# Offset-attention constants prepared two stages earlier, expert dispatch in groups of eight sequences, and TensorE one tile ahead in the sorted rows

## The diff under test

The mask of the score biases is made on GpSimd in the choosing stage. The constants' 13 loads and VectorE's preparation of them stand at the start of the expert stage, in tiles that stay on the chip, and the offset attention has neither. Dispatch runs in 8 groups of eight sequences: each expert has a region of its own in the DRAM list, so a group's slots are known from the counts of the groups before it, and its 8 scatters are issued then. Only the tile behind each expert's last row is filled with empty rows, once the counts are known, and a table of first rows tells the top-1 stage where each tile begins. ScalarE now normalises straight into the rows. In the top-1 stage TensorE's order in a tile's turn is first product of tile i, transposes of tile i+1, second product of tile i-1, with four buffers for the weights in place of two.

```diff
+REGION = N + TILE
+EMPTY_TILE = E * REGION
+SPARE = EMPTY_TILE + TILE
...
-        self.slot_rows = self.dram("slot_rows", [NTILES * TILE + (128 - L) * B, ROW])
+        self.slot_rows = self.dram("slot_rows", [SPARE + (128 - L) * B, ROW])
         self.tile_expert = self.sb("tile_expert", [1, NTILES], I32)
+        self.tile_row = self.sb("tile_row", [1, NTILES], I32)
...
+            pool.memset(offset_bias[:], 0.0).then_inc(bias_masked, 1)
+            pool.wait_ge(bias_masked, 1)
+            for c in range(NCH - 1):
+                pool.affine_select(out=offset_bias[:, c, :], in_=offset_bias[:, c, :], compare_op=ALU.is_ge, fill=-1e30,
+                                   base=NH * (CHUNK * c - OFF_LOCAL), pattern=[[NH, L]],
+                                   channel_multiplier=1).then_inc(bias_masked, 1)
+            for i in range(1, LAST):
+                rows, far = slice(32 * i, 32 * i + 32), OFFS[CHUNK * (NCH - 1) + i]
+                pool.wait_ge(bias_masked, NCH - 1 + i)
+                pool.affine_select(out=offset_bias[rows, NCH - 1, :], in_=offset_bias[rows, NCH - 1, :],
+                                   compare_op=ALU.is_ge, fill=-1e30, base=-far, pattern=[[1, L]],
+                                   channel_multiplier=0).then_inc(bias_masked, 1)
+            pool.wait_ge(bias_masked, NCH + LAST - 1)
...
         @block.scalar
         def _(act):
+            for dst, src in ((T.o_w_qk[:], t["o_wqkv"][:, 0:2 * D].rearrange("d (j e) -> d j e", j=2)),
...
+                act.dma_start(dst, src).then_inc(offset_in, 16)
+            with nc.allow_non_contiguous_dma(reason="384 elements"):
+                act.dma_start(biases[:, 3, :], bass.AP(t["o_bqk"].tensor, 0, [[0, 3], [2, D]])
+                             ).then_inc(offset_in, 16)
+
             def gelus(w, p, s):
...
+            def prepare_offsets():
+
+                dve.memset(T.o_sum_w[:], 0.0).then_inc(o_zeroed, 1)
+                dve.memset(T.o_bias_rows[:], 0.0).then_inc(o_zeroed, 1)
+                dve.memset(T.o_ones_rows[:], 0.0).then_inc(o_zeroed, 1)
+                dve.wait_ge(o_zeroed, 3)
+                dve.memset(T.o_ones_rows[0:3, :], 1.0).then_inc(o_zeroed, 1)
+                dve.wait_ge(offset_in, 16 * 13)
+                dve.tensor_copy(part[0][:], biases[:]).then_inc(o_split, 1)
+                dve.wait_ge(o_split, 1)
+                dve.tensor_scalar(bias_acc[:], part[0][:], T.ident[0:3, 0:1], None, ALU.mult).then_inc(o_split, 1)
...
+                dve.tensor_copy(T.o_bias_rows[0:3], bias_acc[:]).then_inc(o_split, 1)
+
+                dve.tensor_scalar(bias_col[:], cosines[:], amp[:, 0:1], None, ALU.mult).then_inc(o_biased, 1)
+                dve.tensor_scalar(shift[:], shift[:], 1.0, DH ** -0.5, ALU.add, ALU.mult).then_inc(o_scaled, 1)
+                dve.tensor_scalar(T.o_w_out[:], w_out[:], gain[:, 0:1], 0.5, ALU.mult, ALU.mult).then_inc(o_scaled, 1)
+                dve.wait_ge(o_scaled, 2)
...
+                dve.wait_ge(o_biased, 2)
+                dve.tensor_tensor(T.offset_bias[:], T.offset_bias[:], over(bias_col[:], L, 2), ALU.add
+                                  ).then_inc(o_biased, 1)
+
+            prepare_offsets()
             dve.wait_ge(biases_in, 32)
...
+        w_qk, w_vg, w_out_scaled, b_qk = T.o_w_qk, T.o_w_vg, T.o_w_out, T.o_b_qk
+        bias_rows, ones_rows, sum_w, bias = T.o_bias_rows, T.o_ones_rows, T.o_sum_w, T.offset_bias
...
-            pool.wait_ge(bias_steps, 1)
-            for c in range(NCH - 1):
...
-            pool.wait_ge(masked, NCH - 1 + LAST - 1)
             rstd_of(0)
             rstd_of(1)
             pool.memset(dense[0][:], 0.0).then_inc(first_cleared, 1)
-            pool.wait_ge(cleared, 2)
+            pool.wait_ge(cleared, 3)
...
-            pe.wait_ge(weights_in, 16 * 13)
-            pe.wait_ge(scaled, 7)
-            pe.wait_ge(split, 8)
...
-            for dst, src in ((w_qk[:], t["o_wqkv"][:, 0:2 * D].rearrange("d (j e) -> d j e", j=2)),
...
-                act.dma_start(dst, src).then_inc(weights_in, 16)
-            with nc.allow_non_contiguous_dma(reason="384 elements"):
-                act.dma_start(biases[:, 3, :], bass.AP(t["o_bqk"].tensor, 0, [[0, 3], [2, D]])
-                             ).then_inc(weights_in, 16)
-            act.wait_ge(weights_in, 16 * 13)
-            act.wait_ge(cleared, 2)
+            act.wait_ge(cleared, 3)
...
-                dve.memset(v_ones[i][:], 1.0)
-            dve.memset(sum_w[:], 0.0)
-            dve.memset(bias[:], 0.0).then_inc(bias_steps, 1)
-            dve.memset(bias_rows[:], 0.0).then_inc(zero_rows, 1)
-            dve.memset(ones_rows[:], 0.0).then_inc(zero_rows, 1)
-            dve.wait_ge(zero_rows, 2)
-            dve.memset(ones_rows[0:3, :], 1.0).then_inc(cleared, 1)
+                dve.memset(v_ones[i][:], 1.0).then_inc(cleared, 1)
+
             def moments(g):
...
+                if at_least(g, 1):
+                    T.wait_alone(dve, shift_done, g)
                 for b in range(GB):
                     dve.bn_stats(stats[:, b, :], T.H[:, g * GB + b, :]).then_inc(stats_done, 1)
                 T.wait_alone(dve, stats_done, GB * (g + 1))
-                if at_least(g, 1):
-                    T.wait_alone(dve, shift_done, g)
                 for b in range(GB):
                     dve.bn_aggr(mv[:, b, :], stats[:, b, :]).then_inc(mv_done, 1)
...
             moments(0)
-            dve.wait_ge(weights_in, 16 * 13)
-
-            dve.tensor_copy(part[0][:], biases[:]).then_inc(split, 1)
-            dve.wait_ge(split, 1)
-            dve.tensor_scalar(bias_acc[:], part[0][:], T.ident[0:3, 0:1], None, ALU.mult).then_inc(split, 1)
...
-            dve.tensor_tensor(bias_col[:], bias_col[:], pos_bias[:], ALU.add).then_inc(bias_steps, 1)
-            dve.wait_ge(bias_steps, 3)
-            dve.wait_ge(masked, NCH - 1 + LAST - 1)
-            dve.tensor_tensor(bias[:], bias[:], over(bias_col[:], L, 2), ALU.add).then_inc(bias_steps, 1)
             moments(1)
```

Dispatch:

```diff
+            sp.wait_ge(consts, 10)
             sp.dma_start(rows[L:128], over(empty[0:128 - L, :], B)).then_inc(padded, 16)
-            sp.dma_start(T.slot_rows[0:NTILES * TILE, :].rearrange("(i n) c -> n i c", n=128),
-                         over(empty[:], NTILES * TILE // 128)).then_inc(emptied, 16)
+            sp.dma_start(T.slot_rows[EMPTY_TILE:EMPTY_TILE + TILE, :].rearrange("(i n) c -> n i c", n=128),
+                         over(empty[:], TILE // 128)).then_inc(emptied, 16)
             sp.dma_start(T.experts[:], t["m_pack"]).then_inc(experts_in, 16)
             sp.dma_start(T.expert_b2[:], t["m_b2"].rearrange("e d -> (e d)").partition_broadcast(128)
                          ).then_inc(experts_in, 16)
-            sp.wait_ge(emptied, 16)
+            sp.wait_ge(ends_done, 1)
+            for e in range(E):
+                row = sp.value_load(end_row[0:1, e:e + 1], min_val=e * REGION, max_val=e * REGION + N)
+                sp.dma_start(T.slot_rows[bass.ds(row, TILE), :].rearrange("(i n) c -> n i c", n=128),
+                             over(empty[:], TILE // 128)).then_inc(emptied, 16)
+            sp.wait_ge(emptied, 16 * (E + 1))
...
+            def rstd_of(w):
+                pool.wait_ge(mv_done, WB * (w + 1))
+                if w >= 1:
+                    pool.wait_ge(z_done, w)
+                pool.tensor_tensor(var_eps[:], mv[:, :, 1], eps[:], ALU.add).then_inc(eps_added, 1)
+                pool.tensor_scalar(neg_mean[:], mv[:, :, 0], -1.0, None, ALU.mult).then_inc(negated, 1)
+                pool.wait_ge(eps_added, w + 1)
+                pool.tensor_tensor(rstd[:], var_eps[:], neg_half[:], ALU.pow).then_inc(rstd_done, 1)
+                pool.wait_ge(rstd_done, w + 1)
+                pool.wait_ge(negated, w + 1)
+                pool.tensor_tensor(shift_by[:], neg_mean[:], rstd[:], ALU.mult).then_inc(shift_done, 1)
+
+            def dispatch(w):
+                pool.wait_ge(h_copied, w + 1)
+                pool.wait_ge(score_done, w + 1)
+                pool.wait_ge(slot_done, w + 1)
+                if w == 0:
+                    pool.wait_ge(consts, 11)
+                    pool.wait_ge(padded, 16)
+                for b in range(w * WB, (w + 1) * WB):
+                    pool.indirect_dma_start(out=T.slot_rows,
+                                            out_offset=bass.IndirectOffsetOnAxis(ap=slot[:, b:b + 1], axis=0),
+                                            in_=rows[:, b, :], in_offset=None).then_inc(dispatched, 16)
+
+            rstd_of(0)
             pool.iota(rows[0:L, :, 2 * D:2 * D + 1].bitcast(I32), pattern=[[L, B], [0, 1]], base=0,
                       channel_multiplier=1).then_inc(consts, 1)
...
-            pool.wait_ge(h_copied, NG)
-            pool.wait_ge(score_done, 1)
-            pool.wait_ge(slot_done, 1)
-            pool.wait_ge(consts, 9)
-            pool.wait_ge(emptied, 16)
-
-            pool.wait_ge(z_copied, NG)
```

(246 more changed lines are left out.)

390 lines of the change are left out of this document (149 added, 241 removed).

## What the kernel has to compute

```python
def _L1_ffn_ref(x, Wg, bg, W1, b1, W2, b2):
    ...
    xf = x.reshape(-1, d)
    logits = xf @ Wg + bg
    scores = jax.nn.softmax(logits, axis=-1)
    top_s, top_i = jax.lax.top_k(scores, 1)
    idx = top_i[:, 0]
    sc = top_s[:, 0]
    ...
    for e in range(n_experts):
        h = jax.nn.relu(xf @ W1[e] + b1[e]) @ W2[e] + b2[e]
        out = jnp.where((idx == e)[:, None], h, out)
    out = out * sc[:, None]
    return out.reshape(b, s, d)
h = _L0_tok_ref(x, ...)
h = h + _L0_attn_ref(_layernorm(h, axis=-1), ...)
h = h + _L0_ffn_ref(_layernorm(h, axis=-1), ...)
h = h + _L1_attn_ref(_layernorm(h, axis=-1), ...)
h = h + _L1_ffn_ref(_layernorm(h, axis=-1), ...)
```

## Baseline

| what | value |
|---|---|
| median of 3 runs | 1656.04 us (1655.61 to 1658.26) |
| profiled execution, its own time | 1656.05 us |
| its span in the trace | 1654.2 us |
| PE, DVE, ACT, POOL busy | 65%, 52%, 35%, 60% of the span |
| choosing ends, expert stage's first gather | 618 us |
| expert stage's last scatter, offset attention's first work | 834 us, 839 us |
| dispatch's first work, its last scatter | 1295 us, 1443 us |
| top-1 stage | 1451 us to the end |

### Profiler output for the unedited kernel

One profiled execution on the slowest core, in us unless ns is written; L12 is line 12 of the kernel. 1 busy time (PEld: TensorE's weight loads), 2 busy tenths in 40 slices (PEclk: granted clock), 3 DMA queues, 4 the chain that ended last, 5 costly groups with the idle time before them and its releaser, 6 DMA issues. The chain is left out here.

```text
span 1654.2 us, 29655 instructions
## 1 busy us (share of the span) xinstructions
PE 1070.1 (65%) x8133; PEld 705.3 (43%) x8133; DVE 856.1 (52%) x2249; ACT 580.3 (35%) x1838; POOL 1000.1 (60%) x928
## 2 busy tenths in 40 slices
PE   5448888886711117675517999999995750078885
PEld 4315555554211115453402554555453550067775
DVE  4736666666867972111135766776672670023332
ACT  2239898984100113121102333333321330034442
POOL 4947777774300557777749988988880327624443
PEclk9769999998755558787857999999998655589998
DMA  3120000001600104333360444444344562223321
GB/s 69 37 93 13 0 0 0 0 1 31 174 8 0 7 3 98 69 50 68 31 116 11 85 84 71 74 79 85 61 83 81 165 214 106 96 75 85 82 83 31
DMA packets 167674, 104.12 MB, mean 63 GB/s; under 512 B 99449, under 2 KB 160133, under 8 KB 166468
## 3 DMA queue, kind: packets, MB, share of 16 engines
q1 hardware_dynamic: 148885, 81.87, 22.2%
q0 software_dynamic: 16896, 21.23, 6.3%
q10 hardware_dynamic: 1839, 0.36, 0.1%
HBM read 53.95 MB, written 50.41 MB: 63 GB/s over the span
## 5 line engine op out<-in xcount | busy, mean ns | idle before, releaser
L1847 POOL TENSOR_TENSOR oa_prod_pool<-oa_q,oa_k 128x1680 f32<-128x1680 f32 (+7 forms) x128 | 297.5, 2365 | 54.1 <-ACT oa_q L2083 41.6
L701 ACT ACTIVATE at_probs<-at_p_s,at_neg_top 125x125 f32<-125x125 f32 x512 | 178.8, 382 | 37.5 <-DVE at_neg_top L769 37.4
L505 POOL TENSOR_TENSOR at_probs<-at_probs,at_inv_sum 125x500 f32<-125x500 f32 x128 | 127.8, 1019 | 57.5 <-DVE at_inv_sum L774 57.5
L2679 POOL DMA_INDIRECT out_dram<-tp_result,tp_token x80 | 79.8, 998 | 123.3 <-DVE tp_result L2772 111.1
L2190 DVE TENSOR_TENSOR oa_prod_dve<-oa_p_q,oa_k 128x1728 f32<-128x1728 f32 (+1 forms) x64 | 127.8, 2003 | 8.6 <-ACT oa_k L2090 8.6
L1457 POOL DMA_INDIRECT h_rows<-ec_y,ec_rows_out x64 | 100.6, 1572 | 24.3 <-issue 22.9
L1950 PE MATMUL oa_p_zk<-oa_dense,oa_v_ones 125*32 125x125 f32 x1024 | 91.7, 528 | 35.4 <-DMA oa_dense<-diagonals 35.4
L701 ACT ACTIVATION_READ_ACCUMULATOR at_probs<-at_p_s,at_neg_top 125x1 f32 x512 | 114.5, 224 | 0.0
L1146 POOL TENSOR_TENSOR ch_numbers<-ch_hot_lo,ch_seq_no 125x2048 bf16<-125x2048 bf16 x8 | 42.5, 5314 | 106.5 <-DVE ch_hot_lo L1341 106.5
L2740 ACT ACTIVATE tp_hidden<-tp_p_hidden,tp_now 128x256 f32<-128x256 f32 x160 | 70.8, 474 | 98.4 <-PE tp_p_hidden L2704 98.4
L584 PE MATMUL at_p_s<-at_k_heads,at_q 64*125 64x500 f32 x256 | 72.7, 641 | 37.0 <-ACT at_probs L701 35.4
(11 more groups left out here) (343 smaller groups left out, 2614.6 us busy)
## 6 DMA issues: line engine op xcount, KB each, us to landing
slot_rows<-di_empty SPq DMA_DIRECT2D x1, 10320.0 KB, 45.1
tp_rows<-slot_rows SPq DMA_DIRECT2D x40, 258.0 KB, 2.7
diagonals<-oa_probs SPq DMA_DIRECT2D x16, 515.6 KB
oa_dense<-diagonals SPq DMA_DIRECT2D x16, 500.0 KB
oa_dense<-diagonals SPq DMA_DIRECT2D x16, 372.0 KB
experts<-in_m_pack_dram SPq DMA_DIRECT2D x1, 4112.0 KB, 51.2
ec_w<-in_e_w_dram SPq DMA_DIRECT2D x16, 256.0 KB, 3.3
diagonals<-at_zeros SPq DMA_DIRECT2D x2, 1953.1 KB
```

The source lines that it names most:

```text
L505: pool.tensor_tensor(probs[f][:], probs[f][:], over(inv_sum[:, b, half * HALF:(half + 1) * HALF], L, 2), ALU.mult).then_inc(divided, 1)
L701: last = act.activation(probs[f][:, j, :], scores_of(p, f)[:, j, :], ACT.Exp, bias=neg_top[:, b, h:h + 1], scale=-1.0, accum_out=row_sum[: ...
L1847: last = pool.tensor_tensor(prod_pool[SLOT[u]][:, a:e, :, lo:L], query_window(q_sb[p], e - a, lo), key_window(p, e - a, first, lo), ALU.mult)
L2679: pool.indirect_dma_start(out=T.out_rows, out_offset=bass.IndirectOffsetOnAxis(ap=token[a][:, s:s + 1], axis=0), in_=result[a][:, s, :], i ...
```

## Measured

| what | before | after |
|---|---|---|
| median | 1655.82 us (1655.6 to 1658.26, 4 runs) | 1606.74 us (1605.47 to 1607.72, 4 runs) |
| after against before | | 0.97, 95% interval 0.9683 to 0.9717 |
| profiled execution, its own time | 1656.05 us | 1606.57 us |
| its span in the trace | 1654.2 us | 1604.8 us |

The kernel became 49 us faster. That is 24 us short of the forecast of 1583 us, and 2.7 us above the upper end of its range.

What follows compares the result with a forecast made beforehand. The prediction took the stages to run one after another, so a stage's saving reaches the time unless a neighbour takes it back: 1656 - 16 + 4 - 37 - 24 = 1583 us, range 1563 to 1604.

Steps and rivals of the forecast that it cites:

- start of offset attention: Offset attention: without the wait for constants, the first products start near 855 instead of 871.0, 16 us less.
- expert stage: Expert stage: constants' loads and about 6 us of VectorE work delay the first kept rows; loss put at 4 us.
- dispatch: Dispatch: scatters start about 19 us in, with five 2 us calculations between them, and end near 1406, 37 us less.
- top-1: Top-1 stage: working one tile ahead removes 0.6 us of waiting in each of 40 tiles, 24 us less.
- relu wait: Top-1: TensorE's 0.59 us wait per tile for the relus before the second product, claimed to go away.
- the pessimistic case: Top-1 row loads add 1 us per tile (40 us), dispatch's GpSimd waits as before: near 1690 us; slower 0.02.

## Review

### Why the forecast was right in direction and short in size

**The main cause of the gain.** The time fell by 49 us, from 1655.8 to 1606.7 us, and most of it is the dispatch in groups. GpSimd, which must send 64 scatters of 1.27 us each, had stood idle until 66.90 us into the stage; now it starts at 21.25 us, and the stage takes 124.0 us instead of 156.2. With the groups and the table alone, put into the kernel before, dispatch took the same 124.0 us and the whole kernel 1625.3 us against 1651.9 on that chip. The constants add a net 8 to 10 us (8.5 in the two traces, 10 between two kernels that differ in them). The new order on TensorE adds about 11: with the old order put back into the whole change, top-1 took 204.5 us instead of 193.4.

**Where 24 us went astray.** The forecast was 1583 us. The table shows each term of it, in us, with what the two traces show; the remaining 0.6 us are from the stages ahead.

| term | forecast | measured | miss |
|---|---|---|---|
| start of offset attention | -16 | -12.7 | 3.3 |
| expert stage | +4 | +4.2 | 0.2 |
| dispatch | -37 | -32.2 | 4.8 |
| top-1 | -24 | -9.4 | 14.6 |

**Top-1, the step that failed.** The forecast let the relu wait of 0.6 us go away in each of 40 tiles and put the whole 24 us into the sum. The wait did go away. Taken by itself the term was near the right size: with the new order alone, in the kernel before, the stage fell by 25.0 us in the trace, to 3.95 us a tile, and the kernel by 20.9 us in the medians. That is partly luck. In the chains of work that ended last, a tile went from 4.56 us (second product 2.02, first product 1.74, relu and its issue 0.77) to 3.73 us on TensorE alone (1.79, 1.73 and 0.22 for the transposes), 0.8 us and not 0.6; the row loads, which set the pace even without the table, took up to 0.22 us of it back. What failed is that the term was put into the sum beside another part of the change as if the two were independent. The forecast had seen that a row buffer is free only two tiles before it is transposed, and that the loads now read their address from a table. It kept both for the pessimistic case, at 1 us a tile, and put them at nothing in the likeliest one. In truth the first makes a loop of two tiles: transposes, second product, VectorE's finish, issue, load. The second puts 0.64 us more into that loop (0.82 instead of 0.18 us from the result to the issue). Without the table two tiles took 7.9 us; with it they take 8.64 us in the mean where TensorE needs 7.46 (two tiles of 3.73), and the stage takes 193.4 us instead of 177.8. Eight row buffers, with the table and the order kept, show it from the other side: they brought a tile to 3.73 us and the kernel to 1583.1 us on a chip where the kernel before took 1651.9. The same longer loops with only four buffers gave 1599.5 beside 1653.3, so the buffers account for about 15 of these 20 us. Whether the longer loops give the other 5 is not settled: the intervals 0.9652 to 0.9689 (longer loops, four buffers) and 0.9683 to 0.9717 (the change) overlap.

A step of this could have been taken blind. Second product, finish on VectorE, issue, load and transposes can all be read from the kernel before. An estimate from its trace is 4.3 us from the start of the second product to the result, 0.2 to the issue, 2.7 for the load and 0.4 for the transposes, 7.6 us in all, against 7.9 for two tiles at the 3.96 us that the forecast promised. That leaves 0.3 us of room, less than the read of the address then took. Its cost, 0.64 us, stood in no row of the kernel before, where the DMA queue reads no address.

**Dispatch.** The mechanism was right, and the sizes were off. The first scatter was put at 19 us after the stage's start and came at 21.25: the slots were ready at 1306.7, but GpSimd had the next group's normalisation constants in front of the scatter, until 1307.9. The calculations between groups were put at 2 us and took 2.9 us, since GpSimd's power of -0.5 over eight columns takes 1.69 us of it and the first scatter after it starts 0.55 us late. From the first scatter to the end of the last it is 94.4 us instead of 80.7, 13.7 more, where 10 had been put in. VectorE's work for a group did fit under GpSimd's, as the forecast had it.

**Offset attention.** The wait for the constants went, as forecast: the normalisation starts 0.3 us after GpSimd begins the shift. The products start 14.5 us earlier in the stage, not 16: from the end of the shift to them it is 10.45 us and not about 8. ScalarE does the second group's normalisation (1.65 us) before it copies the first group's transposed rows, about 2 us after these are there; before, the late constants had kept everything waiting and this order was not seen. Another 1.8 us are lost later in the stage, between the first products and its end (424.3 to 426.1 us). No experiment looked at that, so it stays open.

**Expert stage.** The price of 4 us was right (4.2), and for the reason given: VectorE's preparation stands before the first kept rows, which come 7.3 us later than before, and GpSimd's first add, which had some room, waits 3.99 us for VectorE and runs 4.2 us later (654.46 instead of 650.28).

**Slower ways.** The pessimistic case had the loads and the table add 1 us to each tile, 40 us in all. (With the dispatch saving nothing its own terms add up to 1684 us, not to the 1690 it names.) The direction of the danger was right, but the cost is not per tile and not additive: in the traces it came to 15.6 us against the order alone, 1.7 of which the table costs under the old order too. For the other 13.9 the medians say less, about 9 us with an uncertainty of some 5. In the change as a whole it ate gain, and the stage still became shorter.

### What to carry to other kernels

When a new order moves a use of a buffer earlier, count in how many tiles the ring of buffers now closes, add up everything in one turn of it (last use, finishing, address, issue, transfer, first use) and compare that with the turn at the tile time that you hope for: the 0.64 us of the address read, hidden in the three-tile loop, went into each turn of the two-tile loop. Two parts of a change that touch the same ring must be costed together, in the likeliest case and not just in the worst. The Trainium skill, page "DMA: Bandwidth & Descriptors", section "Rules for kernel authors", says to issue a DMA early and wait for it late; the runs agree, since eight buffers in place of four, with the same loop length, shortened this stage from 188.7 to 173.1 us.

### What the runs showed of the hardware

- In the top-1 stage, reading a DMA's address from an on-chip table before the issue cost 0.64 us per load on the issuing queue (0.82 against 0.18 us from the end of the result to the issue). With eight row buffers it no longer showed in the pace, 3.73 us a tile.
- GpSimd's power of -0.5 took 1.67 to 1.69 us on 125 rows by 8 columns. Past the first interval of a group the scatters ran at 1.26 to 1.28 us from start to start, 0.96 busy and 0.30 between them.
- TensorE counted as busy for 119.26 of 120 us with the order alone and 120.00 with eight buffers, yet went through 785 and 839 matmuls in that time; at 26 matmuls a tile the tile times give 790 and 836. The window of the kernel with the order alone (columns as in the windows above):

```profile
1480.00:1600.00 120.00, 119.26 (x785) 104.44 (x784) 54.16 (x150) 62.89 (x151) 63.60 (x62) 1.00 0.33 98
```

The counts differ by 6.9%, and the time per tile by 5.9% (3.95 to 3.73 us), at the same granted clock of 1.00. The busy share alone would have said that both stood at the limit; the count of instructions in the window tells them apart, and with the order alone the transposes started only 0.26 to 0.47 us after their rows had landed.
